# Five filler products on TensorE ahead of the first load and five behind the last product, for eight and eighteen

### What is the reference?

```python
# x: (32, 256, 256), ctx: (32, 77, 256), 8 heads of 32, all float32
x = x + attention(layernorm(x), ctx)          # q from x; k, v from ctx; causal mask, softmax, output projection
h = silu(lin(ln(x), w1, s1)) * lin(ln(x), w2, s2)    # 256 -> 1024, ternary weights
h = gelu(lin(h, h1, h1_s))                    # 1024 -> 1024
h = gelu(lin(h, h2, h2_s))                    # 1024 -> 1024
x = x + lin(h, w3, w3_s)                      # 1024 -> 256
```

### What was edited?

Two counts change. Three filler products fewer stand in front of the first pass, and thirteen fewer behind the last product of the branch that runs with these inputs.

```diff
             pe.wait_ge(id_ready, 1)
-            spin(8, fb[:, 3])
+            spin(5, fb[:, 3])
             count_read = []
             one_pass(None, 0, 1, False)
             count = count_read[0]
             with pe.If(count < 1):
                 whole_program(pe, lambda f, a, b: one_pass(f, a, b, False))
-                spin(18, ab[:, 3])
+                spin(5, ab[:, 3])
             with pe.Else():
                 whole_program(pe, lambda f, a, b: one_pass(f, a, b, True))
```

### What does the profiler show before the change?

One profiled execution on the slowest core, in us unless ns is written; L12 is line 12 of the kernel. 1 busy time (PEld: TensorE's weight loads), 2 busy tenths in 40 slices (PEclk: granted clock), 3 DMA queues, 4 the chain that ended last, 5 costly groups with the idle time before them and its releaser, 6 DMA issues.

```text
span 1517.1 us, 20565 instructions
## 1 busy us (share of the span) xinstructions
PE 1513.7 (100%) x7834; PEld 1213.2 (80%) x7834; DVE 838.4 (55%) x1320; ACT 735.7 (48%) x1076; POOL 114.9 (8%) x119
## 2 busy tenths in 40 slices
PE   9999999999999999999999999999999999999999
PEld 6787887878878787887878878787887878878888
DVE  6764835547464564745548464574745548364432
ACT  5753635436363453635436364453635536354442
POOL 1001010010100101010010100101010010100000
DMA  9952322233213222222223212322233223312200
GB/s 373 349 213 71 84 82 63 76 82 97 78 41 103 70 82 78 71 87 71 76 76 98 82 41 82 92 82 78 59 87 83 76 73 89 91 46 68 56 14 15
DMA packets 133184, 137.77 MB, mean 91 GB/s; under 512 B 74018, under 2 KB 105130, under 8 KB 130346
## 3 DMA queue, kind: packets, MB, share of 16 engines
q1 hardware_dynamic: 133162, 137.47, 30.5%
HBM read 77.66 MB, written 48.25 MB: 83 GB/s over the span
## 4 chain that ended last, share of the span: by engine, by line
PE 100%; POOL 0%; issue 0%; POOLq 0%
PE ffn_banks L518 84%; PE att_banks L716 4%; PE att_banks L658 4%; PE att_banks L675 2%; PE att_banks L706 2%; PE ffn_banks L760 1%; PE ffn_banks L750 1%; PE ffn_banks L602 1%; PE ffn_banks L742 0%; PE att_banks L544 0%; PE ffn_banks L544 0%; PE att_banks L691 0%; PE att_banks L646 0%; PE att_banks L640 0%; PE att_banks L632 0%; PE att_banks L725 0%
## 5 line engine op out<-in xcount | busy, mean ns | idle before, releaser
L518 PE MATMUL ffn_banks<-b_hi,h_sb 128*128 128x512 f32 x1024 | 403.3, 394 | 0.0
L518 PE MATMUL ffn_banks<-b_lo,h_sb 128*128 128x512 f32 x1024 | 399.3, 390 | 0.0
L518 PE MATMUL ffn_banks<-a_lo,h_sb 128*128 128x512 f32 x1024 | 398.9, 390 | 0.0
L518 PE MATMUL ffn_banks<-a_hi,h_sb 128*128 128x512 f32 x1024 | 398.7, 389 | 0.0
L831 ACT ACTIVATE a_f<-ffn_banks,vec 128x512 f32<-128x512 f32 x128 | 88.2, 689 | 367.2 <-PE ffn_banks L518 367.2
L974 DVE TENSOR_TENSOR a_lo<-a_f,a_hi 128x512 fp32r<-128x512 f32 x128 | 104.0, 812 | 276.2 <-ACT a_hi L832 276.2
L518 PEld LDWEIGHTS ffn_banks<-b_hi,h_sb 128*128 128x128 f32 x1024 | 192.2, 188 | 45.6 <-issue 6.2
L518 PEld LDWEIGHTS ffn_banks<-a_lo,h_sb 128*128 128x128 f32 x1024 | 192.3, 188 | 39.8
L518 PEld LDWEIGHTS ffn_banks<-a_hi,h_sb 128*128 128x128 f32 x1024 | 192.2, 188 | 39.9
L518 PEld LDWEIGHTS ffn_banks<-b_lo,h_sb 128*128 128x128 f32 x1024 | 192.4, 188 | 39.3
L518 PE MATMUL ffn_banks<-ln_hi,w_sb 128*128 128x512 f32 x512 | 203.6, 398 | 0.0
(11 more groups left out here) (116 smaller groups left out, 1550.1 us busy)
## 6 DMA issues: line engine op xcount, KB each, us to landing
blocks_dram<-blocks SPq DMA_DIRECT2D x30, 512.0 KB, 3.0
attn_t<-blocks_dram SPq DMA_DIRECT2D x60, 256.0 KB
h_bits<-in_h SPq DMA_DIRECT2D x8, 1024.0 KB, 20.8
h_sb<-h_bits SPq DMA_DIRECT2D x8, 1024.0 KB, 10.4
x_in<-in_x SPq DMA_DIRECT2D x15, 512.0 KB, 3.6
row_blocks_dram<-row_blocks SPq DMA_DIRECT2D x15, 512.0 KB, 4.0
row_blocks<-row_blocks_dram SPq DMA_DIRECT2D x60, 128.0 KB, 3.1
out_rows_dram<-out_blocks SPq DMA_DIRECT2D x120, 64.0 KB, 1.9
```

Source lines behind the costliest of these rows:

```text
L518: mm = nc.tensor.matmul(psum, left, right, start=(k == 0 and part == 0), stop=(k == rows - 1 and part == 1))
```

### How long did it take before?

| | |
|---|---|
| median of 3 executions | 1517.88 us (1517.83 to 1518.75) |
| the profiled execution, its own time | 1518.89 us |
| its span in the trace | 1517.1 us |
| granted clock of TensorE, whole span | 1.0 |
| PE busy | 1513.7 us (100%) |
| weight loads (PEld) busy | 1213.2 us (80%) |
| DVE / ACT / POOL busy | 838.4 / 735.7 / 114.9 us |
| DMA | 137.77 MB, mean 91 GB/s |
| fillers in the trace (two records each) | 16 records into ffn_banks, 36 into att_banks |

### What did the forecast say?

The prediction took TensorE to bound the kernel nearly everywhere, so its earlier start and the program's earlier end count. 2.5 us at the end plus 0.4 at the start gave 2.9 us, so 1515.0 us, range 1514.0 to 1517.3.

### Faster or slower?

New time over old: 0.9985, so close to no change.

Both changes together take 1516.25 us (median of 20 executions, 1515.63 to 1516.77) against 1518.51 us before (20 executions, 1517.83 to 1518.92). The ratio is 0.9985, with a 95% interval of 0.9979 to 0.9991. The kernel is 2.26 us faster, with an interval of about 1.4 to 3.2 us. The span of the profiled execution went from 1517.1 to 1514.5 us.

A forecast was written before the change was run, and what follows sets the result against it.

The forecast's parts named there:

- the term for the start: Start of the first pass: three fewer fillers let the first product start 0.8 us earlier, worth 0.4 us at half pace.
- The end was to give 2.5 us: Program end: at most the 2.7 us SyncE waits for TensorE comes off; 2.5 taken, leaving 0.2 for the handshake.
- The thirteen fillers were priced at 0.223 us each: Behind the last product: thirteen removed fillers, two weight loads each, lie on the path of the end, 2.9 us.
- store and TensorE were to arrive about together: Program end after the change: the last store and TensorE arrive at about the same time.
- no later wait seemed long enough to swallow the gain: First pass, after the first product: no later wait seems long enough to swallow the start's 0.4 us.
- The fast pace was to come at the same moment: First pass: if load steps still fall from 0.85 to 0.43 us at the same moment, 0.8 us earlier is worth 0.4.
- The strongest way to the slower side: Gap before first product delays fast pace a 6.4 us stretch, costing 3.2 us; end gives nothing: 1521.1 us; slower, chance 0.05.
- The other half of this way: Program end, in the slower case: the end gives back nothing, since TensorE's own leaving of the branch sets it.

### Why was the prediction right, and where its terms were off?

The forecast was 1515.0 us, 2.9 us under the 1517.88 us that three executions had given, within a range of 1514.0 to 1517.3 us. Measured were 1516.25 us, 2.26 us under a base that is 1518.51 us over 20 executions. The range reached up to 0.6 us under the base of 1517.88, so a much smaller gain would have lain in it as well; the mechanism at the end was right, the term for the start was not seen. The main cause of the gain is that eighteen fillers behind the last product kept TensorE's sequencer, which hands the engine its instructions, from the last branch until 1.86 us behind the end of that product, and so held back TensorE's arrival at the end of the program: with the thirteen at the end removed and the eight at the start kept, the kernel took 1516.39 us against 1518.38, and SyncE's wait for TensorE behind the last store fell from 2.7 to 0.2 us.

- *The base.* Three executions gave 1517.88 us, twenty gave 1518.51. So 0.63 of the 1.25 us by which the forecast missed the time is the base and not the change.
- *The end was to give 2.5 us, capped by the 2.7 us that SyncE waited for TensorE.* The cap was the right one to read, and the size was a little off: 2.0 us measured. The last store landed 2.3 us after its issue in place of 1.8, so 0.5 us went back to the store. In that trace (both changes) the record of an instruction fetch of 16 KB runs from 1510.68 to 1511.92 us, up to and just past the store's first packet at 1511.77, and the store trails off at 20 GB/s; that the one causes the other is likely from the kernels in which a fetch falls within the store, but not shown.
- *The thirteen fillers were priced at 0.223 us each, 2.9 us off TensorE's arrival.* The size held: TensorE reported at the common end 5.47 us behind the end of the last real product with eighteen fillers and 2.66 us behind it with both changes, 2.8 us less. The path was another than the forecast's sum suggests, which stops at the fillers. TensorE did not arrive when its last filler was done (1515.36 us) but 1.5 us later (1516.81), behind the last branch of its sequencer (line 775), which began at 1513.2, while fillers were still queued, and lasted 3.5 us. Counted from the end of the last real product, this branch began 1.86 us behind it with eighteen fillers, 0.52 with twelve, and 1.10 us ahead of it with five: 1.34 us for six fillers and 2.97 for thirteen. Each filler ahead of the branch costs its own time, and what is still queued when the branch begins is hidden by it. Five fillers with 304 columns, busy for 2.56 us where five narrow ones are busy for 1.11, left the start of the branch where it was (1.10 us ahead) and took 1516.09 us against 1516.39. Wide fillers in a number that reaches ahead of the branch were not run.
- *The branch itself.* Its 16 KB fetch started 0.9 us behind it in seven of eight traces, and the branch lasted 3.4 to 3.7 us. With twelve fillers the fetch started 1.96 us behind it, with the last store's packets under way, and the branch lasted 4.35 us, and the store landed late as well; so six fillers fewer gave 0.5 us and not 1.3 (1517.84 against 1518.38 us). In all eight traces the branch ended 1.5 us behind the end of its fetch, also where the fetch was late, so the branch waits for the fetch; what fills the 1.5 us, no run shows. The Trainium skill, in "Runtime: NRT & Kernel Launch", section "Instruction fetch mechanics", states that instructions are refilled in blocks of 16 KiB and that a taken branch with its target outside the current pages must fetch that page before execution goes on. The trace agrees on the size, 82 GB/s over 0.2 us, and with a fetch inside every one of these long branches.
- *After the change, store and TensorE were to arrive about together.* They did: 0.2 us of waiting are left. And with no fillers at the end at all, the fastest executions (1515.62 to 1516.42 us) were no faster than with five.
- *The start was to give 0.4 us.* This step failed. The first product did start 0.76 us earlier, at 4.24 us as forecast, but with five fillers at the start alone the kernel took 1518.59 us against 1518.38, no gain, and with both changes it was only 0.14 us faster than with the end alone, less than the spread of the runs. The forecast said that no later wait seemed long enough to swallow the gain. There is one, 4 us further on: the value weights, loaded as the seventh DMA, which the next group of products (line 760) needs. With the start changed alone it stood 0.44 us for them, 0.20 more than the usual gap, and began its loads at 9.43, against 9.50 before. Over all profiled executions these loads began at 9.10 to 9.50 us with eight fillers, at 8.92 and 9.43 with five, and at 9.33 with none; whenever the products before were through early, the trace names the load as what was waited for, with a gap of up to 1.09 us. It landed between 8.8 and 9.4 us, and in three of the five kernels with eight fillers it already held TensorE. With both changes it landed at 8.9 and line 760 began at 8.92, so in that execution nothing was swallowed there; but the last real product, at 1510.84, ended no earlier than in kernels with eight fillers at the start (1510.71 to 1511.34). None of these comparisons is fine enough to exclude 0.4 us; they give the term no support.
- *The fast pace was to come at the same moment.* It does not keep a moment. The step of the loads of line 742 falls from 0.85 to 0.43 us at 7.8 us in the kernel before and at 7.6 with both changes. With eight fillers at the start and only the end changed (to five, twelve, none and five wide ones), it fell at 7.6, 6.0, 6.8 and 6.7 in four profiled executions, and with the start alone changed at 8.4. With eight fillers, in kernels that are the same up to there, that is a spread of 1.8 us, worth up to 0.9 us at half pace, and more than the term that was forecast; the landing of the value weights then cuts most of it off. The granted clock in the records is 1.00 in this stretch all the same, so the two paces, a factor of two apart as 1.2 and 2.4 GHz are, have to be read from the steps. The Trainium skill, in "TensorE: Matmul & The Clock Gate", section "Part 1: The HAM clock gate", states that the moment of the change depends on a phase that the kernel does not set and varies from run to run; the trace agrees that it varies, with 6.0 to 7.8 us for the same eight fillers. The page gives half a microsecond either way; these five executions spread wider, by 1.8 us in all.
- *The strongest way to the slower side, a gap that makes the fast pace come late, 1521.1 us.* Nothing of that size was seen with five fillers: the fast pace was there at 7.63 us behind a gap of 0.40 us with both changes, and at 8.37 behind a gap of 0.29 with the start alone, where eight fillers had it at 6.0 to 7.8. The other half of this way was that the end gives back nothing, since TensorE's own leaving of the branch sets it. The leaving does set TensorE's arrival, but the branch begins earlier with fewer fillers, and so the end did give back 2.0 us. Some delay by the gap is not excluded by so few executions; it would be one more reason for the missing 0.4 us. With no fillers at the start ten of eleven executions lost 1.3 to 2.7 us against the fastest; whether by this, no trace shows.

### What carries over to other kernels?

Work that only fills time behind the last product is not free because its engine is idle. Read how long the others wait for that engine at the end, and then look at its sequencer: here what counted was when it reached the last branch, which took 3.5 us more. Filler work ahead of that moment cost its full time, work still queued behind it cost nothing. An engine that starts earlier gains only up to the next load, so look past the first wait for the load that lands just in time. Where the change is worth a few us of 1500, take the base from many executions before a term of 0.4 us is worth writing down.

### What did the runs show of the hardware that was not expected?

- The last branch of TensorE's sequencer lasted 3.4 to 3.7 us in seven traces and 4.35 us in the eighth, where its instruction fetch came late. The sequencer reached it 2.1 us before the last of eighteen fillers had ended. In all eight it ended 1.5 us behind the end of its fetch. The fourteen branches of the loop (line 332, 150 to 1339 us), with no 16 KB fetch from 125 to 1341 us of the kernel before, lasted 0.08 to 0.25 us each.
- A single instruction fetch of 16 KB delays a running store. When the fetch fell on the store's tail (twelve fillers) or within it (none), the store landed in 3.6 and 3.7 us in place of 1.8, and its last packets moved one at a time, at 5 to 10 GB/s, only when the fetch was over: with twelve fillers the fetch ended at 1514.34 us and the packets began again at 1514.32, with none at 1514.24 and 1514.23. In the six profiled executions in which no fetch fell on the store's later part, it landed in 1.8 to 2.3 us.
- This makes the time of the end depend on where a fetch falls: twelve fillers took 1517.84 us, five of either width 1516.09 and 1516.39, and none took either 1515.62 to 1516.42 or 1517.64 to 1518.61 us.
- The pace of TensorE at the start changes at a moment that moves by 1.8 us (6.0 to 7.8) between executions with the same code up to there, with the granted clock recorded as 1.00 throughout.
